# Another order of work in the first three head groups of a gated cross attention kernel

## The diff under test

The warm-up has three more matmuls. K0's first two heads are multiplied behind it, ahead of `ln_weight`'s spreading, and V0's first half ahead of the turning of `xn`. V1 is multiplied as float32, unsplit, in parts between the other steps. K2 is loaded and multiplied ahead of Q2. All units up to Q3 land in four pieces, and O0, Q2, V2, O1 and Q3 are split in quarters. The position biases 0 to 2 are loaded later among the weights. Groups 1 and 2 are written out on each engine, and the loops start at group 3; in groups 3 and 4 the order of a few steps of ScalarE and VectorE differs from before.

```diff
-WARM_START = 10
+WARM_START = 13
...
 def unit_order():
...
     for g in range(1, LAST):
-        units += [("K", g), ("Q", g)] if g == 1 else [("Q", g), ("K", g)]
+        units += [("K", g), ("Q", g)] if g <= 2 else [("Q", g), ("K", g)]
         units += [("V", g), ("O", g - 1)]
...
-SPLITS = [unit for unit in UNITS[5:] if unit[0] not in "KL"]
+SPLITS = [unit for unit in UNITS[6:] if unit[0] not in "KL"]
 NTH = {unit: n for n, unit in enumerate(SPLITS)}
-FINE = ("V", 1), ("O", 0)
+FINE = ("O", 0), ("Q", 2), ("V", 2), ("O", 1), ("Q", 3)
...
-    return 4 if unit in (("K", 0), *FINE) else 2 if INDEX[unit] < 12 else 1
+    return 4 if INDEX[unit] <= INDEX[FINE[-1]] else 1
...
+def made_by_pool(unit, n):
+    if unit in FINE:
+        return n == 2 if unit == ("V", 2) else n % 2 == 1
+    return n == (0 if unit == ("O", LAST - 1) else 1) or unit == F
...
 # SyncE
-                if unit == ("Q", 0):
+                if unit == ("K", 1):
                     load_pos(0)
-                if kind == "K" and g >= 1:
+                if unit == ("V", 1):
+                    load_pos(1)
+                if unit == ("Q", 2):
+                    load_pos(2)
+                if kind == "K" and g >= 3:
                     load_pos(g)
...
 # TensorE
-            def project_first_values():
-                for c in range(C):
-                    wait_landed(pe, ("V", 0), c)
-                    end = nc.tensor.matmul(v_bank[:, :], ctx_f32[:, c, :], raw[:, INDEX["V", 0] % RAW_SLOTS, c, :],
+            def project_first_values(g, some):
+                if g == 1 and some[0] == 0:
+                    pe.wait_ge(v_copied, 1)
+                for c in some:
+                    wait_landed(pe, ("V", g), c)
+                    end = nc.tensor.matmul(v_bank[:, :], ctx_f32[:, c, :], raw[:, INDEX["V", g] % RAW_SLOTS, c, :],
                                            start=c == 0, stop=c == C - 1)
-                end.then_inc(v_done, 1)
+                if c == C - 1:
+                    end.then_inc(v_done, 1)
...
 # TensorE, the order of its work
             keep_warm(WARM_START, score_bank)
+            pe.wait_ge(ctx_landed, 16)
+            project_keys(0, [0, 1])
             pe.wait_ge(ones_set, 2)
             pe.wait_ge(ln_landed, 16)
             nc.tensor.matmul(q_bank[:, :], ones_row[:, :], ln_row[:, :], start=True, stop=True).then_inc(ln_spread, 1)
-            pe.wait_ge(ctx_landed, 16)
-            project_keys(0)
+            project_keys(0, [2, 3])
+            project_first_values(0, [0, 1])
             pe.wait_ge(ident_landed, 16)
             pe.wait_ge(xn_ready, 1)
             turn(turn_bank, chunks(xn), x_turned)
-            project_first_values()
+            project_first_values(0, [2, 3])
             pe.wait_ge(xT_copied, 1)
             project_turned(("Q", 0), q_bank, xT_f32, q_done)
             project_keys(1, [0, 1])
...
             project_keys(1, [2, 3])
             pe.wait_ge(qT_copied, 1)
             project_turned(("Q", 1), q_bank, xT_f32, q_done)
+            project_first_values(1, [0, 1])
             turn_probs(0)
-            project_values(1, [0, 1])
+            project_first_values(1, [2])
             attend(0)
+            project_first_values(1, [3])
             scores(1)
-            project_values(1, [2, 3])
             project_out(0)
 
-            for g in range(2, LAST):
+            project_keys(2)
+            turn_probs(1)
+            project_queries(2)
+            attend(1)
+            turn_queries(2)
+            project_values(2, [0, 1])
+            scores(2)
+            project_values(2, [2, 3])
+            project_out(1)
+
+            for g in range(3, LAST):
...
 # ScalarE, ahead of its loop, which now starts at g = 3
+            copy_keys(1)
+            exps(0)
+            round_unit(("O", 0), [0, 1])
+            attention_hi(0)
+            round_unit(("O", 0), [2, 3])
+            copy_values(1)
+            exps(1)
+            round_unit(("Q", 2))
+            copy_keys(2)
+            round_unit(("V", 2), [0, 1, 2])
+            copy_queries(2)
+            round_unit(("V", 2), [3])
+            attention_hi(1)
+            round_unit(("O", 1))
+            copy_values(2)
+            round_unit(("Q", 3), [0, 1])
+            exps(2)
+            round_unit(("Q", 3), [2, 3])
...
 # VectorE, ahead of its loop, which now starts at g = 3
+            copy_queries(1)
             normalize_probs(0)
-            vector_lo(("V", 1), 0)
-            copy_queries(1)
-            vector_lo(("V", 1), 2)
-            for g in range(1, LAST):
-                if g > 1:
+            copy_turned_probs(0)
+            vector_lo(("O", 0), 0)
+            attention_lo(0)
+            vector_lo(("O", 0), 2)
+            bias_scores(1)
+            normalize_probs(1)
+            vector_lo(("Q", 2), 0)
+            vector_lo(("Q", 2), 2)
+            copy_turned_probs(1)
+            vector_lo(("V", 2), 0)
+            vector_lo(("V", 2), 1)
+            copy_turned_queries(2)
+            vector_lo(("V", 2), 3)
+            attention_lo(1)
+            vector_lo(("O", 1), 0)
+            bias_scores(2)
+            vector_lo(("O", 1), 2)
+            vector_lo(("Q", 3), 0)
+            normalize_probs(2)
+            vector_lo(("Q", 3), 2)
...
 # GpSimd, ahead of its loop, which now starts at g = 3
-            for unit in FINE:
-                pool_lo(unit, 1)
-                pool_lo(unit, 3)
-            for g in range(1, LAST):
-                if g > 1:
-                    pool_lo(("V", g))
-                if g > 1:
-                    pool_lo(("O", g - 1))
+            pool_lo(("O", 0), 1)
+            pool_lo(("O", 0), 3)
+            pool_lo(("Q", 2), 1)
+            pool_lo(("Q", 2), 3)
+            mask_pos(2)
+            pool_lo(("V", 2), 2)
+            pool_lo(("O", 1), 1)
+            pool_lo(("O", 1), 3)
+            pool_lo(("Q", 3), 1)
+            pool_lo(("Q", 3), 3)
+            mask_pos(3)
```

More of the change, by code:

```diff
@@ L241, in wait_landed @@
             engine.wait_ge(landed[slot][n], 16 * uses)
[L243 to L246, removed]
         def split_tiles(unit, n):
@@ L345, in project_values @@
                     pe.wait_ge(v_copied, g)
-                if g == 1:
+                if g == 2:
                     pe.wait_ge(ctx_ready, 1)
@@ L350, in project_queries @@
             def project_queries(g, parts=range(C)):
-                if g == 2:
+                if g == 2 and parts[0] == 0:
                     pe.wait_ge(qT_copied, 2)
@@ L496, in _, with round_unit @@
         def _(act):
-            def round_unit(unit):
+            def round_unit(unit, some=None):
                 if NTH[unit] >= SPLIT_SLOTS:
                     wait_multiplied(act, SPLITS[NTH[unit] - SPLIT_SLOTS])
-                for n in range(steps(unit)):
+                for n in range(steps(unit)) if some is None else some:
                     wait_landed(act, unit, (n + 1) * 4 // steps(unit) - 1)
@@ L576, in _ @@
             copy_values(0)
[L577 to L580, removed]
+            copy_keys(1)
[16 more added lines that the diff above has]
+            round_unit(("Q", 3), [2, 3])
+            for g in range(3, G):
                 if g == LAST:
@@ L583, in _ @@
                         center_last(c)
-                if g in (2, 3, LAST):
+                if g in (3, 4, LAST):
                     copy_queries(g)
                 round_unit(("V", g))
-                if g not in (1, 2, 3, LAST):
+                if g in (5, 6):
                     copy_queries(g)
-                if 1 < g < LAST:
+                if g in (3, 4):
+                    copy_keys(g)
+                    attention_hi(g - 1)
+                if g < LAST:
                     round_unit(("O", g - 1))
@@ L593, in _ @@
                     mean_last(1)
-                if g > 1:
+                if g > 4:
                     copy_keys(g)
-                attention_hi(g - 1)
-                if g == 1:
-                    round_unit(("O", 0))
+                    attention_hi(g - 1)
                 if g == LAST - 1:
@@ L741, in _ @@
             bias_scores(0)
+            copy_queries(1)
             normalize_probs(0)
-            vector_lo(("V", 1), 0)
-            copy_queries(1)
-            vector_lo(("V", 1), 2)
-            for g in range(1, LAST):
-                if g > 1:
+            copy_turned_probs(0)
[18 more added lines that the diff above has]
+            vector_lo(("Q", 3), 2)
+            for g in range(3, LAST):
+                if g > 4:
                     vector_lo(("V", g), 0)
                 copy_turned_probs(g - 1)
-                if g > 1:
[L751 to L757, removed]
+                if g in (3, 4):
+                    vector_lo(("V", g), 0)
+                copy_turned_queries(g)
+                if g in (3, 4):
+                    attention_lo(g - 1)
+                vector_lo(("O", g - 1), 0)
+                if g > 4:
```

(14 more changed lines are left out.)

## The computation

```python
# x [8,128,512], ctx [8,128,512], mask [8,128,128]; 32 heads of 128
h = layernorm(x)
xn = rmsnorm(h) * ln_weight
q, k, v = xn @ w_q.T, ctx @ w_k.T, ctx @ w_v.T          # each [128, 4096]
score = where(mask, q @ k.T + position_bias, -inf)      # per head, no scaling
attn = softmax(score) @ v
x1 = x + tanh(g_xattn) * (h + attn @ w_out.T)
out = x1 + tanh(g_ffn) * (layernorm(x1) @ (weight * scale).T + bias)
```

## The kernel as it stood

| | us |
|---|---|
| median of 3 runs (145.79 to 146.78) | 146.21 |
| the profiled execution, its own time | 146.38 |
| its span (the eight cores: 142.2 to 144.8) | 144.8 |
| TensorE busy | 134.2 (93%) |
| VectorE, ScalarE, GpSimd busy | 88.8, 83.4, 75.6 |
| ctx has landed, ScalarE starts on it | 7.28 |
| xn is ready | 13.33 |
| group 2's K2 starts, group 3's K3 starts | 44.65, 59.46 |
| a split product of 128x512, from start to start where nothing waits | 0.235 (twelve: 2.8) |
| V0's eight instructions, in the chain of waits | 3.44 |
| four turns, one group's attention, one group's scores, in the chain | 0.44, 0.89, 0.89 |

### Profiler output for the unedited kernel

One profiled execution on the slowest core, in us unless ns is written; L12 is line 12 of the kernel. 1 busy time (PEld: TensorE's weight loads), 2 busy tenths in 40 slices (PEclk: granted clock), 3 DMA queues, 4 the chain that ended last, 5 costly groups with the idle time before them and its releaser, 6 DMA issues.

```text
span 144.8 us, 2814 instructions; the slowest of 8 cores (142.2 to 144.8 us)
## 1 busy us (share of the span) xinstructions
PE 134.2 (93%) x822; PEld 113.7 (79%) x822; DVE 88.8 (61%) x138; ACT 83.4 (58%) x174; POOL 75.6 (52%) x39
## 2 busy tenths in 40 slices
PE   4669999999979999999999999999999999888882
PEld 1139869997659987998899889987998889766872
DVE  1045111356863994299458948794476587994882
ACT  0420260193938955595496578466889496897020
POOL 0000033025892899089939399948580813676600
PEclk9975899999999999999999999999999999999999
DMA  2999999999999999999999999999999994000002
GB/s 74 157 306 280 303 346 355 341 341 311 319 326 310 338 343 329 330 331 374 319 346 335 350 319 357 345 348 299 296 304 161 293 339 188 7 0 5 0 2 72
DMA packets 9809, 38.02 MB, mean 262 GB/s; under 512 B 1473, under 2 KB 1857, under 8 KB 7106
## 3 DMA queue, kind: packets, MB, share of 16 engines
q1 hardware_dynamic: 9072, 37.23, 80.0%
q10 hardware_dynamic: 722, 0.61, 2.0%
HBM read 37.57 MB, written 0.26 MB: 261 GB/s over the span
## 4 chain that ended last, share of the span: by engine, by line
PE 78%; DVE 5%; DMA 4%; POOL 4%; issue 4%; ACT 1%; ACTq 1%; DVEq 0%; POOLq 0%
PE k_bank L313 22%; PE q_bank L313 5%; PE attn_bank L401 4%; DMA ln_row<-ln_weight 4%; PE score_bank L391 4%; POOL w_lo L833 4%; PE q_bank L335 4%; PE v_bank L335 4%; PE q_bank L337 4%; PE out_bank L335 4%; PE out_bank L338 4%; PE v_bank L337 4%; PE v_bank L338 4%; PE out_bank L337 4%; PE q_bank L338 4%
## 5 line engine op out<-in xcount | busy, mean ns | idle before, releaser
L833 POOL TENSOR_TENSOR w_lo<-raw,w_hi 128x1024 fp32r<-128x1024 f32 (+1 forms) x24 | 60.9, 2554 | 38.8 <-ACT w_hi L503 38.7
L633 DVE TENSOR_TENSOR w_lo<-raw,w_hi 128x1024 fp32r<-128x1024 f32 (+1 forms) x22 | 38.6, 1754 | 6.9 <-ACT w_hi L503 6.7
L503 ACT ACTIVATE w_hi<-raw 128x1024 fp32r<-128x1024 f32 (+1 forms) x46 | 42.1, 974 | 0.1
L313 PEld LDWEIGHTS k_bank<-ctx_f,raw 128*128 128x128 f32 x256 | 32.9, 206 | 1.8 <-issue 1.3
L313 PE MATMUL k_bank<-ctx_f,raw 128*128 128x128 f32 x256 | 33.8, 290 | 0.0
L528 ACT ACTIVATE probs<-masked_scores,neg_max 128x129 f32<-128x129 f32 x32 | 12.5, 393 | 24.4 <-DVE neg_max L657 24.4
L839 POOL TENSOR_TENSOR masked_pos<-pos,mask_add 128x512 f32<-128x512 f32 x8 | 10.3, 1286 | 21.3 <-DMA pos<-pos_bias 21.3
L335 PE MATMUL v_bank<-w_hi,ctxT_hi 128*128 128x512 f32 x28 | 12.2, 435 | 0.3 <-DVE w_lo L633 0.3
L335 PE MATMUL out_bank<-w_hi,attnT_hi 128*128 128x512 f32 x28 | 11.4, 407 | 0.2
L338 PE MATMUL out_bank<-w_hi,attnT_lo 128*128 128x512 f32 x28 | 11.1, 397 | 0.0
L338 PE MATMUL v_bank<-w_hi,ctxT_lo 128*128 128x512 f32 x28 | 11.1, 396 | 0.0
(11 more groups left out here) (122 smaller groups left out, 207.4 us busy)
## 6 DMA issues: line engine op xcount, KB each, us to landing
raw<-weights SPq DMA_DIRECT2D x21, 1024.0 KB, 20.1
raw<-weights SPq DMA_DIRECT2D x18, 512.0 KB, 15.2
raw<-weights SPq DMA_DIRECT2D x12, 256.0 KB, 14.0
pos<-pos_bias SPq DMA_DIRECT2D x8, 256.0 KB, 16.6
ctx_f<-ctx_T ACTq DMA_DIRECT2D x1, 256.0 KB, 6.1
x_sb<-x ACTq DMA_DIRECT2D x1, 256.0 KB, 7.7
bias_row<-ffn_bias SPq DMA_DIRECT2D x1, 256.0 KB, 19.8
out<-h SPq DMA_DIRECT2D x2, 128.0 KB, 1.7
```

The costliest lines, as they stand in the source:

```text
L313: end = nc.tensor.matmul(bank[:, n * P:(n + 1) * P], raw[:, INDEX[unit] % RAW_SLOTS, n, c * P:(c + 1) * P], tokens[:, c, :], start=c == 0, ...
L503: nc.scalar.activation(hi, landed_f32, ACT.Copy).then_inc(hi_pieces, 1)
L633: nc.vector.tensor_tensor(lo, landed_f32, hi.bitcast(F32), ALU.subtract).then_inc(lo_vector, 1)
L833: nc.gpsimd.tensor_tensor(lo, landed_f32, hi.bitcast(F32), ALU.subtract).then_inc(lo_pool, 1)
```

## Timing with the edit

The edit cost 1.7% of the run time.

The changed kernel takes 149.17 us (median of 4 runs) beside 146.5 us for the kernel before. The ratio is 1.0172, 95% interval 1.0127 to 1.0216: it is slower by 1.7%, where 3% faster was forecast. Runs that fell on cores with a lower clock, here one of the four at 155.88 us, are left out of this and of every later ratio. The profiled execution took 148.88 us; its cores span 145.2 to 147.3 us.

What follows compares the result with a forecast made beforehand. The prediction took TensorE to bound the opening and everything from 44.7 us, with GpSimd's splits from 32 to 44.7 us: 146.2 - 4.0 - 1.4 + 0.9 = 141.7 us, range 139.7 to 144.6.

Steps and rivals of the forecast that it cites:

- the sum: Whole kernel: 146.2 us, less 4.0 for the opening, less 1.4 net from 32 to 44.7 us, plus 0.9 for loads.
- The step that failed: From 44.7 us on: TensorE works without a break, about 14.65 us a group, so the end moves by the opening's gain.
- Loads run ahead of it: From 44.7 us on: weights land before TensorE needs them; only 0.9 us was taken off for later loads.
- The gap and the clock: Opening: filling TensorE's 2.46 us idle gives 2.4 us, faster clock in K0 2.8, less about 1.2 of waits; 4.0 us.
- four units up to Q0: Opening: these units, about 3.8 MB with the small inputs, have landed at about 17.4 us.
- 1.4 less 0.9: 1.4 us net gain from 32 to 44.7 us, less 0.9 for V2, O1 and Q3 landing shortly before use.
- V1's 0.6: V1 multiplied unsplit: costs TensorE 0.6 us, but frees ScalarE, VectorE and GpSimd.
- The rival named: Clock stays at 0.5 until 16 us, V2 to Q3 arrive late: 146.8 us; no own chance, within 1% had 0.09.

## Looking back

### Why the prediction was wrong

The forecast was 141.7 us; the kernel takes 149.17. In the median core the opening gave 1.5 us and not 4.0, groups 1 and 2 cost 0.8 us where they were to give 0.5, and groups 3 to 5 cost 3.5 us where the sum had nothing: 2.5, 1.3 and 3.5 us, together 7.3 of the 7.5 us between the two times.

**The main cause.** In groups 3 and 4 the change also reorders ScalarE's and VectorE's steps: VectorE subtracts V's first half behind the copy of the turned probabilities instead of ahead of it. There it stands behind a wait for TensorE and runs beside GpSimd's subtraction, in 3.33 us instead of 1.23 us, and TensorE waits 1.43 and 1.03 us for V3 and V4. With that order alone in the kernel before, groups 3 to 5 take 16.0, 16.0 and 15.3 us instead of 14.65 us each, 3.4 us in sum, and the kernel is slower by 2.5%; in the median core the changed kernel has the same periods within 0.1 us. In the kernel before with that order 2.1 us of TensorE's waits are for VectorE's subtraction and 0.5 us for ScalarE's copy of the queries. How much of the 3.4 us is VectorE's order and how much ScalarE's wasn't separated.

**The step that failed.** "From 44.7 us on TensorE has work without a break, about 14.65 us a group, and loads run ahead of it; so the end moves by what the opening gains." The first half described the kernel before rightly; the conclusion took groups 3 to 7 as untouched. The sum held no term for them, and it needed one of +3.5 us (K3 to K7 62.07 us in the median core instead of 58.59). That TensorE had no idle time there showed that the splits came in time, not by how much. The diff showed the reordering.

**"Loads run ahead of it" was wrong as well.** They were ahead by very little. With only the new opening in the kernel before, the time did not move (ratio 1.0015): of 2.2 us gained where Q0 starts 0.45 was left where K3 starts, against a run with the old opening on the same chip, and behind it ScalarE waited up to 5.9 us for weights. In the changed kernel ScalarE waited 2.6 to 6.5 us for them from 20 to 57 us, in the kernel before 0 to 1.8. With the old order put back in the changed kernel it still took 1.4% more than the kernel before, with 4.3 to 5.8 us of such waits. With half of Q2, V2 and K3 to K7 left unloaded besides, the kernel with the old order took 1.2% less than the kernel before, and each group 14.65 us. The trace before shows the transfers busy all through, at 330 to 344 GB/s in each 20 us from 20 to 100 us. The Trainium skill, DMA: Bandwidth & Descriptors, Specifications, puts the memory's limit at about 358 GB/s per core; these averages agree, though one slice of 3.6 us reads 374. SyncE's 35.1 us of waits for a free slot do not show loads far ahead: with the DMA engines' share at 0.99 to 1.01 in each of these stretches, there was work in their queue all the while.

**The smaller pieces.** The forecast had no term for them. They cost about 1.4% once the order of steps is out of the way (ratio 1.0136 with four pieces up to Q3, 0.9996 with those of before), and nothing that shows while it is not. The order put back alone took the ratio from 1.0172 to 1.0136, with intervals that overlap; the larger pieces alone left the groups as slow as they were; both together took it to 0.9996, 1.8% less. Each of the two limits hid the other. Why small pieces bring fewer bytes no run shows.

**The gap and the clock were right in kind.** TensorE's idle 2.46 us vanished, the granted clock was 1.00 from 10 to 15 us where it was 0.50, and K0's 32 instructions took about 4.2 us instead of 6.56. Q0 started 2.2 us earlier on the slowest core, not 4 us: V0's quarters came late (waits of 0.34 and 1.12 us; from 10 to 15 us the transfers ran at 235 GB/s where they had run at 304), and the slowest core before was the worst of eight. The other cores started Q0 at 16.1 to 19.3 us, one with K0 at 3.84 us already. The median core gained 1.5 us. The forecast's four units up to Q0 are three, K0, V0 and Q0; its 3.8 MB fits three.

**Groups 1 and 2.** A net gain of 0.5 us was forecast (1.4 less 0.9). From Q0 to K3 the slowest core took 0.9 us more than before, the median core 0.8. The 1.4 came from 12.7 us less 10.7 us of work, read as waits for GpSimd's splits, less V1's 0.6; but in that stretch TensorE had one such wait, of 0.59 us. V1 unsplit and the new waits (0.28 us for the queries' copy, 0.22 for O1, 0.48 and 0.20 for Q3's quarters) outweigh it.

**The rival named** had the clock staying low and V2 to Q3 arriving late. The clock rose (1.00 where it was 0.50), and TensorE waited only 1.2 us in all between K2 and K3; the loss lay behind both.

### What to carry to other kernels

A stage without idle time on its bounding engine says nothing of its slack: before a change is priced, look at the diff for every reordering in that stage, and at when each input was ready. A subtraction on VectorE that fits into a moment when GpSimd is idle is worth more than its own duration; moved behind a wait, it lost both the moment and its speed (3.33 us instead of 1.23). When two limits stand close to each other, lifting one alone shows little: undo the suspects together as well as one by one, and lighten the loads to see whether they are the next limit.

### What the runs showed that was not expected

- VectorE's subtraction of 128x1024 took 1.23 us alone and 2.94 and 3.33 us where it started 0.5 and 0.1 us behind GpSimd's. Both times it ended 1.1 us after GpSimd's had ended, so it lost nearly all of the time that GpSimd's took. In the kernel before one that started 0.5 us ahead of GpSimd's took 1.21 us, and GpSimd's 2.97 instead of 2.35.
- Pieces of 256 KB (2 KB per partition) brought the weights more slowly than pieces of 512 KB: 0.5 MB less had landed at 60 us and 0.7 MB less at 70 us in traces of two chips, 0.5 and 0.6 MB less in two traces of one chip that differ in more than the pieces.
- The opening differs from core to core in one execution of the kernel before: Q0 starts between 16.07 and 20.20 us, and K0 takes 3.84 us on one core and 5.33 to 6.56 us on the seven others. Behind the warm-up TensorE had idled 1.20 us on the one and 1.28 to 2.46 us on the others.
- The new opening does not always keep the clock. With it alone in the kernel before, one core of eight waited 1.73 us for K0's second quarter; its granted clock was 0.72 from 10 to 16 us, and K0's second half took 3.58 us instead of 2.05.
- The profile's mean granted clock was 1.000 also on the core whose K0 took 5.96 us, so on that core the record doesn't show the slow stretch; the durations do.
